# Router, ranks and slot numbers moved from attention to shared gate/up, and down-weight pieces of the second half begun at other tiles

**Profiler page.** One profiled execution on the slowest core, in us unless ns is written; L12 is line 12 of the kernel. 1 busy time (PEld: TensorE's weight loads), 2 busy tenths in 40 slices (PEclk: granted clock), 3 DMA queues, 4 the chain that ended last, 5 costly groups with the idle time before them and its releaser, 6 DMA issues.

```text
span 1042.7 us, 18988 instructions; the slowest of 8 cores (1035.8 to 1042.7 us)
## 1 busy us (share of the span) xinstructions
PE 991.9 (95%) x6835; PEld 502.4 (48%) x6835; DVE 433.4 (42%) x842; ACT 270.4 (26%) x508; POOL 298.6 (29%) x348
## 2 busy tenths in 40 slices
PE   3999899999999999999999999999999999998994
PEld 1454444555544444444454544465555556543442
DVE  3756676666632121212111111245454545554642
ACT  3753433455531111111011200012222222321110
POOL 3135445565422110000234422120000000165451
PEclk9899999999999999999999999999999999999897
DMA  8592111132039964610344464256656542198341
GB/s 245 165 228 50 22 22 22 21 56 48 3 58 107 96 48 83 111 28 1 99 134 150 134 146 128 80 102 137 101 108 122 102 81 42 33 218 203 107 136 52
DMA packets 33721, 99.81 MB, mean 96 GB/s; under 512 B 7355, under 2 KB 7643, under 8 KB 30944
## 3 DMA queue, kind: packets, MB, share of 16 engines
q0 software_dynamic: 16256, 66.38, 35.2%
q1 hardware_dynamic: 17232, 32.22, 9.9%
q10 hardware_dynamic: 144, 0.00, 0.0%
HBM read 123.45 MB, written 21.27 MB: 139 GB/s over the span
## 4 chain that ended last, share of the span: by engine, by line
PE 87%; DVE 5%; issue 3%; DMA 2%; POOL 1%; ACT 1%; another core or an unknown queue 0%; SPq 0%; DVEq 0%; ACTq 0%; POOLq 0%
PE pb L628 11%; PE pb L638 11%; PE pb L564 11%; PE pb L600 11%; PE pb L575 9%; PE pb L379 9%; PE pb L659 8%; PE pb L597 5%; PE pb L388 3%; PE pb L347 2%; PE pb L444 2%; PE pb L459 1%; PE pb L394 1%; DMA hT<-x 1%; DVE xr L1039 1%
## 5 line engine op out<-in xcount | busy, mean ns | idle before, releaser
L379 PE MATMUL pb<-xr,e2gu 128*128 128x512 bf16 x512 | 126.5, 379 | 0.0
L564 PE MATMUL pb<-xr,e2gu 128*128 128x512 bf16 x512 | 120.1, 379 | 1.1 <-ACT e3a L1129 0.9
L659 PE MATMUL pb<-xr,hT 128*128 128x512 bf16 (+1 forms) x450 | 104.8, 386 | 8.2 <-DVE xr L1039 8.2
L575 PE MATMUL pb<-xr,e2gu 128*128 128x512 bf16 x448 | 105.8, 379 | 0.0
L1185 ACT ACTIVATE hT<-pb 128x512 bf16<-128x512 f32 (+3 forms) x105 | 44.2, 422 | 231.7 <-PE pb L628 231.7
L974 DVE TENSOR_TENSOR hT<-hT,pb 128x512 bf16<-128x512 bf16 x56 | 38.5, 688 | 150.8 <-PE pb L575 150.8
L1135 ACT ACTIVATE misc<-pb 128x512 bf16<-128x512 f32 (+1 forms) x128 | 68.2, 584 | 112.0 <-PE pb L444 112.0
L1014 DVE TENSOR_TENSOR hT<-hT,pb 128x512 bf16<-128x512 bf16 (+3 forms) x105 | 49.0, 466 | 107.0 <-PE pb L638 101.0
L1263 POOL TENSOR_TENSOR misc<-misc 128x512 bf16<-128x512 bf16 x64 | 72.3, 1130 | 73.2 <-ACT misc L1135 72.6
L981 DVE TENSOR_TENSOR misc<-pb,misc 128x512 f32<-128x512 f32 x32 | 22.1, 692 | 150.2 <-PE pb L600 139.8
L1158 ACT ACTIVATE hT<-pb 128x512 bf16<-128x512 f32 x64 | 38.1, 597 | 166.7 <-PE pb L564 166.6
(11 more groups left out here) (210 smaller groups left out, 1398.5 us busy)
## 6 DMA issues: line engine op xcount, KB each, us to landing
e2gu<-GUs POOLq DMA_DIRECT2D x16, 512.0 KB, 9.5
misc<-x SPq DMA_DIRECT2D x32, 256.0 KB, 3.1
z<-misc SPq DMA_DIRECT2D x32, 256.0 KB, 2.0
e<-GUr POOLq DMA_DIRECT2D x8, 1024.0 KB, 8.5
e2gu<-GUr POOLq DMA_DIRECT2D x8, 1024.0 KB
hT<-x SPq DMA_DIRECT2D x10, 512.0 KB, 6.4
e2gu<-Wqk POOLq DMA_DIRECT2D x8, 512.0 KB, 5.8
e3a<-Dr POOLq DMA_DIRECT2D x8, 512.0 KB, 10.9
```

Of the source, the lines that this page charges most:

```text
L379: mm = pe.matmul(bank[:], wqk[it % 2][:, 0 if kind == "q" else 1, i, :], xnT[:, i, 512 * n:512 * (n + 1)], start=(i == 0), stop=(i == 7))
L564: mm = pe.matmul(pb[GB[k % 4]][:], gu[f % 4][:, 0, td, :], xnT[:, td, 512 * n:512 * (n + 1)], start=(td == 0), stop=(td == 7))
L575: mm = pe.matmul(pb[UB[k % 4]][:], gu[f % 4][:, 1, td, :], xnT[:, td, 512 * n:512 * (n + 1)], start=(td == 0), stop=(td == 7))
L659: mm = pe.matmul(bank[0:n, :], hr[f][:, 128 * t:128 * t + n], down_weights(d, f), start=(f == 0), stop=(f == 15))
```

**Starting point.**

| quantity | value |
|---|---|
| median of 3 runs | 1043.5 us (1043.39 to 1148.36) |
| profiled execution, its own time | 1044.24 us |
| its span (slowest core; the others from 1035.8) | 1042.7 us |
| TensorE busy | 991.9 us (95%) |
| VectorE, ScalarE, GpSimd busy | 433.4, 270.4, 298.6 us |
| router operations on VectorE, first to last start | 118.2 to 122.9 us |
| rank sums on TensorE | 133.8 to 134.2 us |
| last slot operations on VectorE, first to last start | 156.0 to 158.1 us |
| indirect DMAs that place rows, first to last start | 305.5 to 389.3 us |

**Task.**

```python
xn  = layernorm(x)                                   # [2048, 1024] per core
att = attention(xn, Wq, Wk, Wv, Wo)                  # 16 heads, window 128, key 0 and row 0 global
hard = one_hot(argmax(xn @ W_router + router_bias))  # 2 experts, one per row
w    = where(hard > 0.5, ste(hard, softmax(xn @ W_router)), 0)
routed = sum_e w[:, e] * ((silu(xn @ Wg[e]) * (xn @ Wu[e])) @ Wd[e])
shared = (silu(xn @ Sg) * (xn @ Su)) @ Sd
out = x + att + routed + shared                      # hidden size 2048 in both
```

**Modification.** The router now runs on VectorE at `k` = 0 of shared gate/up, the slot arithmetic at `k` = 6 and 10 to 13. The rank sums leave the list of fillers and run behind gate 5 in a free part of bank 7, and the row-0 product of attention waits until they have been read. GpSimd places rows from weight load 6 instead of 4 on, and begins `load_wd(1)` at load 15 instead of 14. In routed down, the seven remaining weight pieces of the second half follow the stores of tiles 0, 1, 3, 4, 6, 7, 9 instead of 0, 2, 4, 6, 8, 10, 12. The exponential of the router on ScalarE stays in attention step 9.

```diff
@@ filler(it)
         if i == 4:
             out.append((("s", it), 1))
-        elif i == 9 and it == 1:
-            out.append((("r",), 1))
...
+    rank_ps = pb[7][:, 320:337]
...
@@ tensor_program
-            else:
-                pe.wait_ge(slot_vec.sem, slot_vec.at("h0b"))
-                pe.wait_ge(set_vec.sem, set_vec.at("ones"))
-                pe.wait_ge(tri_in.sem, 16)
-                pe.matmul(bank[:, 0:16], tri, h0b, start=True, stop=False, skip_group_check=True)
-                for nt in range(NT):
-                    mm = pe.matmul(bank[:, 1 + nt:17], onesb, h0b[:, nt:nt + 1].broadcast_to([128, 16 - nt]),
-                                   start=False, stop=(nt == NT - 1), skip_group_check=True)
...
+        def ranks():
+            pe.wait_ge(fill_act.sem, fill_act.at("s", NP - 1))
+            pe.wait_ge(slot_vec.sem, slot_vec.at("h0b"))
+            pe.wait_ge(set_vec.sem, set_vec.at("ones"))
+            pe.wait_ge(tri_in.sem, 16)
+            pe.matmul(rank_ps[:, 0:16], tri, h0b, start=True, stop=False, skip_group_check=True)
+            for nt in range(NT):
+                mm = pe.matmul(rank_ps[:, 1 + nt:17], onesb, h0b[:, nt:nt + 1].broadcast_to([128, 16 - nt]),
+                               start=False, stop=(nt == NT - 1), skip_group_check=True)
+            mm.then_inc(rank_mm.sem, rank_mm.tick("sums"))
+
         def row0_out():
+            pe.wait_ge(slot_vec.sem, slot_vec.at("ranks"))
             pe.wait_ge(fill_act.sem, fill_act.at("s", NP - 1))
...
             if k >= 8:
                 up(k)
+            if k == 5:
+                ranks()
             if k == 7:
                 row0_out()
@@ vector_program
-            if G == 10:
-                router()
-            if G == 16:
-                take_groups(0, 3)
-            elif G == 17:
-                take_groups(3, NG)
-            elif G == 18:
-                group_starts()
-            elif G == 19:
-                slot_numbers()
...
         for k in range(64):
-            if k == 60:
+            if k == 0:
+                router()
+            elif k == 6:
+                slots()
+            elif k == 10:
+                take_groups(0, 3)
+            elif k == 11:
+                take_groups(3, NG)
+            elif k == 12:
+                group_starts()
+            elif k == 13:
+                slot_numbers()
+            elif k == 60:
                 slot_rows()
             h_mul(k)
@@ gpsimd_program
-        g.wait_ge(slot_vec.sem, slot_vec.at("i"))
-        g.wait_ge(pad_out.sem, 16)
         for f in range(4, 16):
             load_gu(f)
             if f == 6:
                 load_wd(0)
-            if f < 12:
-                place(2 * f - 8)
-                place(2 * f - 7)
-            if f == 14:
+                g.wait_ge(slot_vec.sem, slot_vec.at("i"))
+                g.wait_ge(pad_out.sem, 16)
+            if 6 <= f < 14:
+                place(2 * f - 12)
+                place(2 * f - 11)
+            if f == 15:
                 g.wait_ge(slot_out.sem, 256)
                 load_wd(1)
...
             store_y(j)
             if j + NZ < NJ:
                 fetch_z(j + NZ)
-            if j < 13 and j % 2 == 0:
-                load_draw(1, 1 + j // 2)
+            if j in (0, 1, 3, 4, 6, 7, 9):
+                load_draw(1, 1 + (0, 1, 3, 4, 6, 7, 9).index(j))
```

More of the change, by code:

```diff
@@ L273, in emit @@
     o0_mm, o0_vec = signal("o0_mm"), signal("o0_vec")
+    rank_mm = signal("rank_mm")
     g_mm, g_act = signal("g_mm"), signal("g_act")
@@ L395, in fill @@
                                start=(i == 0), stop=(i == 7))
-            elif key[0] == "s":
+            else:
                 it = key[1]
@@ L721, in v_evac, with slots @@
             return end
-        def slots(key):
-            v.wait_ge(fill_mm.sem, fill_mm.at(*key))
+        def slots():
+            v.wait_ge(rank_mm.sem, rank_mm.at("sums"))
             v.wait_ge(slot_vec.sem, slot_vec.at("pay"))
[L726 to L730, removed]
+            v.tensor_copy(left[:, 0:1], rank_ps[:, 16:17])
+            v.tensor_copy(slotf[:, 0, :], rank_ps[:, 0:16])
+            v.tensor_sub(slotf[:, 1, :], cst[:, 25:41], rank_ps[:, 0:16]).then_inc(
+                slot_vec.sem, slot_vec.tick("ranks"))
+            v.wait_ge(slot_vec.sem, slot_vec.at("ranks"))
         def take_groups(first, last):
@@ L812, in fill_evac @@
                     fill_vec.sem, fill_vec.tick(*key))
-            elif key[0] == "r":
-                slots(key)
         def first_v_evac(nt):
```

**Outcome.** The kernel now needs 1.1% less time.

The kernel after took 1034.0 us in the median of 10 runs, 1031.5 at the lowest; the kernel before, run beside it, 1047.75 us in the median of 10, 1043.4 at the lowest. The ratio is 0.9889 with a 95% interval of [0.9835, 0.9942]: 1.1% faster, inside the 2% line. Predicted were 1032.4 us and a range of 1028 to 1038.5.

The account below looks back on a forecast made before the run. The prediction took TensorE to bound the kernel at both places that the change touches. It summed 1043.5 - 5.9 (attention) - 5.2 (wait in routed down) = 1032.4 us, range 1028 to 1038.5.

Parts of the forecast that it names:

- two separate gains: In attention 5.9 us of TensorE's waits go, and at the turn of the halves in routed down 5.2 us.
- the steps of attention run full without the router and slot work: Attention: without that work on VectorE, TensorE regains 2.65 + 3.22 = 5.87 us and these steps run like those around them.
- no new stall arises in shared gate/up: Shared gate/up: the moved router (about 5 us) and slot list (at most 4 us) make TensorE wait nowhere new.
- The room for them: Shared gate/up: VectorE has room for the moved work, being busy 0.69 us in 5 us while TensorE is busy throughout.
- the selection of down weights for tile 17: Routed down: with the last piece landing near 953 us, its 3.36 us hide behind tile 16, saving 5.2 of 5.3 us.
- the price of a wait: Attention and routed down: removed waits were counted at 5.87 us and 5.2 us.
- the other 2.9 us of such waits: Routed down: TensorE's remaining waits for selections of down weights, 2.9 us, stay.

**Why the prediction was right, and where it missed.**

The forecast was 1.1% faster by two separate gains, and 1.1% faster is what came: ratio 0.9889 [0.9835, 0.9942]. The main cause is that two kinds of waits of TensorE were taken away. Both were shown one at a time, by the typical core (each core's median over the runs, and of the eight cores the median). With the router, rank sums and slot arithmetic moved alone it took 1031.9 us in place of 1038.1, and with the weight pieces begun earlier alone 1031.9 us as well; with both, 1025.6 us. By the time of the slowest core the moved work alone is clear of noise (ratio 0.9943 [0.9907, 0.9979]) and the pieces alone are not (0.9988 [0.9953, 1.0024]).

- That the steps of attention run full without the router and slot work was right. TensorE's waits for the normalization fell from 6.1 to 0.5 us, and with the router alone put back in attention a wait of 2.6 to 2.9 us returned on every core and the typical core lost 3.8 us. The rank sums, which also left attention, did not make that wait.
- That no new stall arises in shared gate/up was right. The longest wait there is 0.9 us, as before, and the stage is 0.4 us longer on every core, as the rank sums now run there. The router's operations ran 3.4 us in one go and ended 7.5 us ahead of their first use. The room for them was read late in the stage, where VectorE works 0.69 us in 5; where they went it had worked 1.80 us in 5, and that was still room enough.
- That the selection of down weights for tile 17, the first of the second half, hides behind tile 16 once its last piece is begun three tiles earlier came out, but with no margin. The wait at tile 17 (3.8 to 5.3 us by core) went to 0.6 us or less on every core. With the last piece alone begun late again, a wait of 2.6 to 4.2 us and 4.0 us of the typical core came back, so the begin of the last piece is what counts. The forecast let it land after 9.99 us, as before; it took 12.8 to 13.4 us on cores 0 to 3, and on cores 1 and 4 the copy had to wait for it, 0.18 and 0.58 us of TensorE's time. That it still sufficed was luck.
- **The step that failed is the price of a wait: the forecast counted 5.2 us for the wait at tile 17 and 5.87 us for those in attention, a wait's own length each time.** TensorE's clock fell from 2.4 to 1.2 GHz over the wait at tile 17: on all eight cores the fifteen matmuls behind it took 4.75 to 6.14 us in place of 3.40, so this wait cost 1.35 to 2.7 us more than its length. Behind the router's wait in attention the six matmuls that follow took 1.77 to 2.76 us on five cores of eight, and 1.46 us, the full rate, on three.
- That the other 2.9 us of such waits stay as they are was wrong on the slowest cores: 3.22 and 3.12 us in one piece on cores 5 and 7 where it had been 2.50 and 1.66, some 20 us behind the start of tile 17 instead of some 40, and now with the lower clock behind them (fifteen matmuls in 5.08 and 6.33 us in place of 3.40). They go with the early last piece (last section); what delays the copies stays open. This took back on the core that sets the time what the missing clock term added: core 7 won 3.0 us in routed down where core 0 won 6.2 us. That the sum came out so close is luck in part, as these two pulled against each other; the lowest runs differ by 11.9 us (1043.4 and 1031.5), beside 11.1 us forecast.

**What to carry to other kernels.**

Price a wait of the matrix engine by its length and by the matmuls that follow it: read the granted clock and the duration of the next group behind the wait, and add what it loses against the same group elsewhere. Serial, small work was cheap here on an engine's list where that engine had little else to do and the first use of the result was far off (VectorE busy 1.80 us in 5, first use 7.5 us later). A load that must be complete before a copy can start is timed back from the copy by the transfer's length under load, and the begin of its last piece is the one to move; leave a margin, as the length changes with the order of the transfers (8.5 to 9.4 us before, 12.8 to 13.4 after, on cores 0 to 3).

**What the runs showed that was not expected.**

The same wait lets the clock fall on one core and not on another. Kernel before, timeline of TensorE, first core 5:

```profile
124.93 0.27 PE L498 MATMUL pb<-ident_s,misc 128*128 128x128 bf16 x2 [2.65 <-DVE misc L917]
125.06 1.46 PE L379 MATMUL pb<-xr,e2gu 128*128 128x512 bf16 x6
```

and core 7:

```profile
123.31 0.37 PE L498 MATMUL pb<-ident_s,misc 128*128 128x128 bf16 x2 [2.65 <-DVE misc L917]
123.48 2.70 PE L379 MATMUL pb<-xr,e2gu 128*128 128x512 bf16 x6
```

A wait of 2.65 us on both, the same six matmuls behind it: 1.46 us on core 5, 2.70 us on core 7. The mean granted clock from 118 to 128 us was 1.00 on cores 3, 5 and 6 and 0.83 to 0.87 on the other five. So a wait of this length may or may not pay the extra, core by core, and one core's trace does not tell it.

The rest of the waits in routed down is a copy that starts late, for a cause that the trace does not name. Kernel after, timeline of VectorE and of ScalarE, core 7:

```profile
968.30 3.35 DVE L1046 COPY xr<-e2gu 128x6144 bf16 x1 [5.53 <-remote]
```

```profile
968.35 3.70 ACT L1186 COPY xr<-e2gu 128x2048 bf16 x2 [15.08 <-remote]
```

and core 0, the same copies:

```profile
965.26 3.35 DVE L1046 COPY xr<-e2gu 128x6144 bf16 x1 [2.56 <-PE pb L664]
```

```profile
965.31 1.90 ACT L1186 COPY xr<-e2gu 128x2048 bf16 x1 [12.11 <-PE pb L664]
```

On core 0 they start when the tile that frees their buffer ends; on core 7 that tile's last matmul started at 964.85 us, and VectorE's copy began 3.45 us later, released by nothing that the profile names. TensorE lost 3.12 us by it. ScalarE copies its part of the same weights on its own: by the kernel it waits for the end of the same tile, and not for VectorE. It began 0.05 us after VectorE on both cores. So it was not VectorE alone that paused; what both wait for, the end of TensorE's tile, reached both late.

Such a wait stood on cores 5 and 7 before (2.50 and 1.66 us) and on cores 4 to 7 after (1.57, 3.22, 1.30 and 3.12 us), in one profiled execution each; on cores 0 to 3 none was above 0.4 us. Cores 5 and 7 are mostly the two that set the time. It goes with the early last piece. With the pieces early alone, cores 5 and 7 waited 3.11 and 3.16 us some 20 us behind the start of tile 17 (and 1.69 and 1.61 us some 20 us further on), and with the router alone put back 3.14 and 3.18 us. With the work moved alone, and with the last piece alone late, they waited 0.15 us there, and 1.68 to 2.48 us some 20 us further on, as in the kernel before. So with the last piece early this wait stands sooner and is longer, and part of what was won at tile 17 is lost again on the cores that set the time. What delays the signal stays open.
